# Expert rows added onto the tokens' rows by accumulating indirect DMAs, the last stage without gathers, logits by quarters

### What does this kernel compute?

```python
def _moe(x, gate_w, w1, w2):                  # T = 4096 tokens, D = 512, 8 experts, top 2
    capacity = int(CAP_FACTOR * T * TOP_K / N_EXPERTS)            # 1280 rows an expert
    logits = x_flat @ gate_w
    probs = jax.nn.sigmoid(logits)
    _, sel = jax.lax.top_k(probs, TOP_K)
    w_topk = jnp.take_along_axis(probs, sel, axis=1)
    w_topk = w_topk / (jnp.sum(w_topk, axis=-1, keepdims=True) + 1e-06)
    ...                                       # rank of each pick within its expert
    scatter_idx = jnp.where(valid, slot, N_EXPERTS * capacity)
    padded = jnp.zeros((N_EXPERTS * capacity + 1, D), x.dtype).at[scatter_idx].set(x_rep)
    h = jax.nn.gelu(jnp.einsum('ecd,edf->ecf', padded_x, w1), approximate=False)
    out_padded = jnp.einsum('ecf,efd->ecd', h, w2).reshape(N_EXPERTS * capacity, D)
    out_rep = jnp.where(valid[:, None], out_padded[gather_idx], 0.0)
    out_w = out_rep * w_topk.reshape(-1)[:, None]
    return out_w.reshape(T, TOP_K, D).sum(axis=1).reshape(B, S, D)
src = x + _gqa(x, qw, qb, kw, kb, vw, vb, ow, ob)
src = _rmsnorm(src, norm1_w)
src = src + _moe(src, gate_w, w1, w2)
return _rmsnorm(src, norm2_w)                 # the caller adds its own residual, x1
```

### What does the change do?

Each row sent to an expert becomes 528 elements long and carries the token's number, its two experts and their two weights behind its 512 values; rows of the table that stay empty carry the numbers of 512 spare rows. In the expert stage VectorE works out each row's weight from these, multiplies the rows of a finished tile by it on their way out of PSUM, and an indirect DMA adds the tile onto the tokens' rows in `src_d`; these DMAs wait for one another. The last stage loads the sums and x1, without gathers; four of eight chunks of x1 are loaded at the end of the expert stage, into the buffers of the raw weights. In the attention stage the logits are computed as four quarters of the contraction on four column groups of TensorE, copied out, and summed by four further matmuls; `SR` has two buffers, and four of the eight sends of a chunk go into the next chunk's time. Loops over experts on three engines are written out.

```diff
             def logits(c, at, rows_read):
                 bank = take(at)
                 pe.wait_ge(a_read, rows_read)
-                for t in range(TT):
-                    for k in range(DK):
-                        last = nc.tensor.matmul(ps_a[:, bank, t * E:(t + 1) * E], srT[:, t, k, :], gw[:, k, :], start=(k == 0), stop=(k == DK - 1))
+                for k in range(DK):
+                    last = nc.tensor.matmul(ps_a[32 * k:32 * (k + 1), bank, :], gw[:, k, :], srT[:, :, k, :], start=True, stop=True)
+                last.then_inc(a_mm, 1)
+
+            def logits_summed(c, at, quarters_read):
+                bank = take(at)
+                pe.wait_ge(a_read, quarters_read)
+                for t in range(TT):
+                    last = nc.tensor.matmul(ps_a[:, bank, t * E:(t + 1) * E], sq[:, t * P:(t + 1) * P], fold[:], start=True, stop=True)
                 last.then_inc(a_mm, 1)
...
-    SENDS = {(3, 0): (0,), (3, 1): (1,), (3, 2): (2,), (3, 4): (3,), (3, 5): (4,), (3, 6): (5,), (3, 7): (6,), (3, 9): (7,)}
+    SENDS = {(3, 1): 0, (3, 3): 1, (3, 5): 2, (3, 7): 3}
+    LATE_SENDS = {(0, 1): 4, (0, 3): 5, (0, 5): 6, (0, 7): 7}
...
-        SR = s.sb("SR", [P, TT, D])
+        SR = s.sb("SR", [P, 2, TT, DX])
...
-            def store(e, b, t):
-                n = FIRST[b] + t
-                hold(pool, y_out, NT * e + n + 1)
-                pool.dma_start(ye_v[bass.ds(e, 1), :, n:n + 1, :].rearrange("a p t d -> p (a t d)"), YE[:, n % 2, :]).then_inc(y_st[n % 2], 16)
+            def add_rows(e, b, t):
+
+                n = NT * e + FIRST[b] + t
+                pool.wait_ge(meta_made, META * (NB * e + b + 1))
+                if n > 0:
+                    pool.wait_ge(y_added, 16 * n)
+                hold(pool, y_out, n + 1)
+                nc.gpsimd.indirect_dma_start(out=src_rows, out_offset=bass.IndirectOffsetOnAxis(ap=token[:, b, t:t + 1].bitcast(U32), axis=0),
+                                             in_=YE[:, n % 2, :], in_offset=None, compute_op=ALU.add).then_inc(y_added, 16)
...
-                    if not first or n >= 2:
-                        dve.wait_ge(y_st[n % 2], 16 * (NT // 2 * e + n // 2))
-                    nc.vector.tensor_copy(YE[:, n % 2, :], ps_y[:, n % 2, :]).then_inc(y_out, 1)
+                    if NT * e + n >= 2:
+                        dve.wait_ge(y_added, 16 * (NT * e + n - 1))
+                    dve.wait_ge(meta_made, META * (NB * e + b + 1))
+                    nc.vector.tensor_scalar(YE[:, n % 2, :], ps_y[:, n % 2, :], weight[:, b, t:t + 1], None, ALU.mult).then_inc(y_out, 1)
...
-                sp.dma_start(SR[:, i, :, :], src_d[c].rearrange("(t p) d -> p t d", p=P)).then_inc(sr_in[i], 16)
-                sp.dma_start(X1[:, i, :, :], x1_d[c].rearrange("(t p) d -> p t d", p=P)).then_inc(x1_in[i], 16)
+            def load(c):
+                sp.dma_start(SR[:, c, :, :], src_d[c].rearrange("(t p) d -> p t d", p=P)).then_inc(sr_in[c], 16)
+
+            for c in range(PRE):
+                load(c)
+            for c in range(PRE, NC):
+                load(c)
+                sp.dma_start(X1[:, c - PRE, :, :], x1_d[c].rearrange("(t p) d -> p t d", p=P)).then_inc(x1_in[c - PRE], 16)
...
-                        nc.gpsimd.indirect_dma_start(out=YG[:, c % YB, t, k, :], out_offset=None, in_=ye_d,
-                                                     in_offset=bass.IndirectOffsetOnAxis(ap=slots[:, c, k, t:t + 1].bitcast(U32), axis=0)).then_inc(yg_in[c % YB], 16)
...
-                        nc.vector.scalar_tensor_tensor(rows[:, t, :], YG[:, c % YB, t, k, :], wts[:, c, k, t:t + 1], rows[:, t, :],
-                                                       ALU.mult, ALU.add).then_inc(added, 1)
```

More of the change, by code:

```diff
@@ L34 @@
 E, F = 8, 1024
+TOKEN, EXPERTS, WEIGHTS, DX = D, D + 1, D + 3, D + 16
 CAP = int(1.25 * N * 2 / E)
-KEEP = 1
+PRE = 4
 NEG = -9e15
@@ L701, in slots @@
                 for pos, what in enumerate(ORDER[g][kt]):
-                    if what in "ORLK" and first or what == "M" and last and g == KV - 1 or what in "BVD":
+                    if what in "ORLNK" and first or what == "M" and last and g == KV - 1 or what in "BVD":
                         continue
@@ L843, in store_src, with body @@
                 hold(sr_made, TT * c + TT)
[L844 to L851, removed]
+                sp.dma_start(src_d[c].rearrange("(t p) d -> p t d", p=P), SR[:, c % 2, :, 0:D]).then_inc(src_st, 16)
+            def body(c, first=False, last=False):
                 nxt = None if last else (c + 1)
@@ L860, in body @@
                         store_src(c - 1)
-                    if g == 3 and not first:
-                        store_slots(c - 1)
                     if not (last and g == KV - 1):
@@ L873, in _ @@
             sp.dma_start(norm_row[:], over_rows(norm1)).then_inc(const_in, 16)
-            sp.dma_start(gw[:], gate_w.rearrange("(k p) e -> p k e", p=P)).then_inc(const_in, 16)
+            sp.wait_ge(dve_const, 1)
+            sp.dma_start(gw[:, :, 0:E], gate_w.rearrange("(k p) e -> p k e", p=P)).then_inc(const_in, 16)
             for g in range(1, KV):
                 load(0, g)
-            zeros = SR[:].rearrange("p t d -> p (t d)")
+            zeros = SR[:, 0].rearrange("p t d -> p (t d)")
             xe_rows = xe_d.rearrange("(n p r) d -> n p (r d)", p=P, r=ZR)
             maxima_to(0, 1)
-            hold(zero_made, 1)
+            hold(zero_made, 3)
+            sp.dma_start(src_d[NC].rearrange("(t p) d -> p t d", p=P), SR[:, 0, :, 0:D]).then_inc(zero_st, 16)
             body(0, first=True)
-            body(1, second=True)
-            for i in range(2, NC - 1):
+            for i in range(1, NC - 1):
                 body(i)
             body(NC - 1, last=True)
-            load_y(NC - 1, False)
+            load_y(NC - 1)
             store_src(NC - 1)
-            store_slots(NC - 1)
-            for sem in (src_st, slot_st, wt_st, y_in):
+            for sem in (src_st, y_in):
                 sp.wait_ge(sem, 16 * NC)
             sp.wait_ge(sent, 16 * 2 * TT * NC)
-            sp.wait_ge(zero_st, 16 * NZ)
+            sp.wait_ge(zero_st, 16 * (NZ + 1))
         @block.gpsimd
@@ L902, in _ @@
                 nc.gpsimd.memset(ecap[:, e:e + 1], float(e * CAP)).then_inc(const_made, 1)
-            pool.wait_ge(const_made, 3 + 2 * E)
+            pool.wait_ge(const_made, 4 + 2 * E)
             nc.gpsimd.affine_select(out=before[:], in_=ones[:], compare_op=ALU.is_gt, fill=0.0, base=0,
                                     pattern=[[1, P]], channel_multiplier=-1).then_inc(const_made, 1)
+            nc.gpsimd.iota(number[:, 0, :], [[P, TT]], base=0, channel_multiplier=1).then_inc(numbered, 1)
+            nc.gpsimd.iota(number[:, 1, :], [[1, ZR]], base=N, channel_multiplier=ZR).then_inc(numbered, 1)
+            pool.wait_ge(numbered, 2)
+            nc.gpsimd.tensor_copy(token[:], number[:, 0, :]).then_inc(numbered, 1)
+            nc.gpsimd.tensor_tensor(fold[:], ident[:, 0:E], ident[:, 32:32 + E], ALU.add).then_inc(fold_made, 1)
+            for k in range(2, DK):
+                pool.wait_ge(fold_made, k - 1)
+                nc.gpsimd.tensor_tensor(fold[:], fold[:], ident[:, 32 * k:32 * k + E], ALU.add).then_inc(fold_made, 1)
+            pool.wait_ge(zero_made, 2)
+            nc.gpsimd.tensor_copy(SR[:, 0, :, TOKEN], number[:, 1, :]).then_inc(zero_made, 1)
             pool.wait_ge(const_in, 48)
@@ L1016, in body @@
                         if (g, n) in SENDS:
-                            send(c - 1, SENDS[g, n])
+                            send(c - 1, (SENDS[g, n],))
+                        if (g, n) in LATE_SENDS and c > 1:
+                            send(c - 2, (LATE_SENDS[g, n],))
             body(0, first=True)
@@ L1172, in project_out @@
                     dve.wait_ge(y_in, 16 * c + 16)
-                nc.vector.tensor_tensor(SR[:, t, :], ps_a[:, bank, :], SR[:, t, :], ALU.add).then_inc(a_read, 1)
+                nc.vector.tensor_tensor(SR[:, c % 2, t, 0:D], ps_a[:, bank, :], SR[:, c % 2, t, 0:D], ALU.add).then_inc(a_read, 1)
             def rows_out(c, t, at):
@@ L1178, in rows_out, with quarters_out @@
                 nc.vector.tensor_copy(srT[:, t, :, :], ps_a[:, bank, :].rearrange("p (k n) -> p k n", k=DK)).then_inc(a_read, 1)
+            def quarters_out(c, at):
+                count, bank = at
+                dve.wait_ge(a_mm, count + 1)
+                nc.vector.tensor_copy(sq[:], ps_a[:, bank, :]).then_inc(a_read, 1)
             def choose(c, at):
@@ L1359, in rows_transposed @@
                 for k in range(DK):
-                    last = nc.tensor.transpose(ps_a[:, bank, k * P:(k + 1) * P], SR[:, t, k * P:(k + 1) * P], ident[:])
+                    last = nc.tensor.transpose(ps_a[:, bank, k * P:(k + 1) * P], SR[:, c % 2, t, k * P:(k + 1) * P], ident[:])
                 last.then_inc(a_mm, 1)
@@ L1484, in phase_experts @@
         w2l = s.sb("w2l", [P, FK, D], F32R)
-        XE = s.sb("XE", [P, 2, WB, D])
```

(98 more changed lines are left out.)

158 lines of the change are left out of this document (80 added, 78 removed).

### What does the profiler show before the change?

The page is one execution under the profiler, slowest core; times in us unless marked ns, Lnnn a source line. Parts: engine busy times, 40 slices in busy tenths (PEclk is TensorE's granted clock), DMA queues, the critical chain, the costliest instruction groups (busy, mean ns, idle before and its releaser), DMA issues. The chain is left out here.

```text
span 3556.2 us, 47058 instructions
## 1 busy us (share of the span) xinstructions
PE 3164.5 (89%) x16936; PEld 2047.9 (58%) x16936; DVE 2184.4 (61%) x3738; ACT 1615.2 (45%) x3252; POOL 2012.8 (57%) x912
## 2 busy tenths in 40 slices
PE   5877799999999999999999999975999999999900
PEld 4665444554454554544544545434999999999900
DVE  5776788778687778777787877712333333333245
ACT  2332166656555556555565655543334433333311
POOL 2342099879889889889798898871000000000064
PEclk7998599999999999999999999986999999999955
DMA  3443634222222213121121211003222222222066
GB/s 103 154 161 138 167 103 135 59 42 52 49 44 51 49 34 78 22 60 51 31 60 41 54 43 34 13 27 141 72 72 90 78 87 71 94 88 72 27 242 212
DMA packets 199217, 284.62 MB, mean 80 GB/s; under 512 B 86295, under 2 KB 91415, under 8 KB 196485
## 3 DMA queue, kind: packets, MB, share of 16 engines
q1 hardware_dynamic: 176720, 221.11, 21.8%
q0 software_dynamic: 16640, 51.77, 4.0%
q10 hardware_dynamic: 5685, 9.49, 0.7%
HBM read 169.17 MB, written 115.41 MB: 80 GB/s over the span
## 5 line engine op out<-in xcount | busy, mean ns | idle before, releaser
L1132 DVE TENSOR_REDUCE p_mxp<-p_ps_a 128x1 f32<-128x512 f32 x2048 | 1282.0, 681 | 251.7 <-PE p_ps_a L1308 238.5
L1052 ACT ACTIVATE p_PR<-p_ps_b 128x512 f32<-128x512 f32 x2048 | 1065.5, 603 | 787.0 <-PE p_ps_b L1322 773.4
L924 POOL TENSOR_TENSOR p_PP<-p_PP,p_PR 128x2048 f32<-128x2048 f32 x224 | 1026.7, 4583 | 37.8 <-ACT p_PR L1052 14.8
L1308 PE MATMUL p_ps_a<-p_KS,p_QS 96*128 96x512 f32 x2048 | 837.7, 441 | 33.9 <-DMA p_KS<-kh_d 17.0
L1322 PE MATMUL p_ps_b<-p_QS,p_KS 98*128 98x512 f32 x2048 | 761.7, 419 | 6.8 <-ACT p_PR L1052 5.9
L920 POOL TENSOR_TENSOR p_PP<-p_PR 128x2048 f32<-128x2048 f32 x128 | 586.8, 4584 | 214.6 <-ACT p_PR L1052 190.2
L1308 PEld LDWEIGHTS p_ps_a<-p_KS,p_QS 96*128 96x128 f32 x2048 | 391.0, 195 | 476.8 <-DVE p_mxp L1132 311.5
L1561 POOL DMA_DIRECT2D ye_d<-p_YE x80 | 43.3, 541 | 897.8 <-DVE p_YE L1670 897.8
L1328 PE MATMUL p_ps_pv<-p_PR,p_VS 128*32 128x512 f32 x4096 | 525.3, 614 | 0.0
L1322 PEld LDWEIGHTS p_ps_b<-p_QS,p_KS 98*128 98x128 f32 x2048 | 391.8, 192 | 204.6 <-ACT p_PR L1052 119.2
L1606 ACT ACTIVATE p_hf<-p_ps_h 128x384 f32<-128x384 f32 (+1 forms) x256 | 112.0, 438 | 558.6 <-PE p_ps_h L83 553.1
(11 more groups left out here) (169 smaller groups left out, 3398.1 us busy)
## 6 DMA issues: line engine op xcount, KB each, us to landing
p_w_raw<-in_L_ffn_w SPq DMA_DIRECT2D x16, 2048.0 KB, 8.6
xe_d<-p_SR SPq DMA_DIRECT2D x20, 1024.0 KB, 9.3
ye_d<-p_YE POOLq DMA_DIRECT2D x80, 256.0 KB, 2.3
p_QS<-qh_d SPq DMA_DIRECT2D x64, 256.0 KB, 3.9
p_KS<-kh_d SPq DMA_DIRECT2D x64, 256.0 KB, 6.7
p_XE<-xe_d SPq DMA_DIRECT2D x16, 768.0 KB, 7.2
p_X<-in_x SPq DMA_DIRECT2D x8, 1024.0 KB, 7.4
x_d<-p_x SPq DMA_DIRECT2D x8, 1024.0 KB, 4.5
```

Source lines behind the costliest of these rows:

```text
L924: nc.gpsimd.tensor_tensor(PP[:, buf, :, :], PP[:, buf, :, :], PR[:, tile_at(u, tile), :, :], ALU.add).then_inc(add_made, 1)
L1052: nc.scalar.activation(PR[:, tile_at(u, kt), j, :], ps_b[:, n % BK, :], ACT.Exp, scale=SCALE).then_inc(ex_made, 1)
L1132: nc.vector.reduce_max(mxp[:, a // (S // CH), a % (S // CH):a % (S // CH) + 1], ps_a[:, bank, :], AXX).then_inc(a_read, 1)
L1308: nc.tensor.matmul(ps_a[:, bank, :], QS[0:96, g, j, t * P:(t + 1) * P], KS[0:96, g, kb * CH:(kb + 1) * CH], start=True, stop=True).then_in ...
```

### How long did it take before?

| what | value |
|---|---|
| time, median of three runs | 3558.53 us |
| profiled execution: its own time | 3558.09 us |
| profiled execution: span | 3556.2 us |
| busy: PE, DVE, POOL, ACT | 89%, 61%, 57%, 45% |
| HBM read and written | 169.17 and 115.41 MB |
| packets on the software queue (q0) | 16640, 51.77 MB |

### What was expected?

The prediction took the last stage as bound by transfers and TensorE as full or nearly full in the expert and attention stages. It summed 3558 less 78 less 5 to 3475 us, range 3440 to 3530.

### What happened to the run time?

Change in run time: -3.6%.

The changed kernel takes 3426.43 us, the median of four runs (3421.5 to 3431.9), against 3556.72 us for the kernel before: a ratio of 0.9635, interval 0.9614 to 0.9656. Its profiled execution spans 3425.8 us, 130.4 us less than before. Three instants split this: GpSimd's first operation of the expert stage, VectorE's start on the last row tile, and the end of the span.

The account below looks back on a forecast made before the run.

Parts of the forecast that it names:

- bound by transfers, 21 MB at 287 GB/s are 73 us: Last stage: transfers alone bind it; the 21 MB left after the change take 73 us at 287 GB/s.
- 7 + 9 + 73 + 5 = 94 us: Kernel end: last add lands 7 us, stage switch up to 9, transfers 73, tail 5.
- in the attention stage I count 5 us: Attention stage: rewritten logits save perhaps 1.5 us a chunk, half given back to extra copy and PSUM turn; 5 us in all.
- TensorE should not wait in the expert stage: Expert stage: adds land in 7 to 9 us, row tiles average 10.6 us apart, two buffers carry a burst of three.
- The feared case: Expert stage: 80 serial adds of 14 us need 1120 us, some 200 too many; end near 3680 us; one in ten.

### Why was the prediction wrong?

The direction was right, the size was not: forecast 3475 us with 3440 to 3530, measured 3426.4. The gain was 130 us, not 83: the attention stage gave some 50 us more than its term, the last stage some 17 more, and the expert stage, which had no term, took 18 back and so hid part of the miss.

The main cause of the outcome is the last stage: 93 of the 130 us between the two traces. It no longer gathers 16.8 MB, no longer sums on VectorE (5.4 us a chunk), loads half of x1 earlier, and has a buffer for every load. Two runs split it. In the kernel before, with nothing but the loads issued at once into buffers of their own, the stage fell from 162.2 to 124.4 us and the kernel to 0.990 of its time. In the changed kernel with its loads held back as with two buffers the stage took 80.4 instead of 68.0 us. So the larger part, 56 to 82 us by the order in which one counts, is the removed work, and 12 to 38 us are the freed loads. How the removed work divides among gathers, sums and x1 was not tried.

The step "bound by transfers, 21 MB at 287 GB/s are 73 us" failed in its premise. Before, VectorE waited 8.0 to 12.0 us for the loads of five chunks, each issued only after its last pass on an earlier chunk had ended: a chain with one chunk's loads in flight. In the first 20 us, with gathers running ahead, the DMA engines were 0.96 busy at 349 GB/s; from 3434 us on 0.69 at 234 GB/s. The 0.83 at 287 GB/s is a mean over full and half-empty stretches, so I priced the bytes with a rate that the chain had held down. With the loads issued at once and nothing else changed, the kernel before moved 347 to 387 GB/s with the same bytes; the changed kernel moved 356 and then 407. The Trainium skill, "DMA: Bandwidth & Descriptors", section "Measured (HBM→SBUF, 128 partitions, SWDGE, issued from GpSimd)", gives 341 GB/s for a transfer of 1 MB and 425 for 16 MB on a single busy core. These are loads issued from GpSimd; the trace's 356 and 407 GB/s, from loads and stores of 1 MB that SyncE and ScalarE issued and that ran side by side, lie between the two. The whole stretch from the last row tile's DMA to the end was forecast as 7 + 9 + 73 + 5 = 94 us and took 77.2: 9.2 for landing and switch together, 68.0 for the stage.

The step "in the attention stage I count 5 us" failed, and by the most. Up to the expert stage the changed kernel gained 55 us. I costed the logits by TensorE's own time and did not look at what followed them. That own time was right: 3.63 us before and 1.06 and 0.95 after make 1.6 us a chunk, against 1.5 forecast. Before, TensorE's granted clock fell to half for 3.4 to 6.8 us twice a chunk, thirteen times between 460 and 2300 us, and after the change never in that stretch. One fall came behind the sixteen narrow matmuls, or while they ran, and then they took up to 5.1 us: with these put back alone the kernel took 31 us more, and the fall was back. The other came at the chunk's head, where GpSimd, full with sums of 4.6 us and eight sends of about 1.15 us in one quarter, was late and TensorE waited 2.9 us: with the eight sends put back together alone the kernel took 30 us more, and that wait and that fall were back while the clock around the logits held. The two overlap, because GpSimd carries a delay from the logits to the chunk's head: with the old logits alone TensorE waited 0.6 to 1.1 us at four of six chunk heads, and its clock fell there too. Undone alone the two cost 4.7 and 5.1 us a chunk, together 8.3. So the later sends, which the second row buffer allows and which the forecast gave no term at all, were worth as much as the logits. The granted clock stood at 0.50 or 1.00 in every record here, at nothing between. The Trainium skill, "TensorE: Matmul & The Clock Gate", section "What's actually happening", names two states, 1.2 and 2.4 GHz, and the trace agrees.

The step "TensorE should not wait in the expert stage" was right: TensorE was busy for all of 720 us, and the adds landed in 4.6 us in the median, less than the 7 to 9 estimated. The feared case, 80 adds of 14 us one after another, did not come; single adds took up to 19.2 us, and the waits for them, 90.5 and 39.0 us in all, stayed on GpSimd and VectorE. Still the stage became 18 us longer, which I had as nothing, and 17 of these lie in TensorE's own matmuls: 13.4 us in the second product, whose matmuls start 234 ns apart instead of 227, and 3.7 in the first. The 234 ns stand before the first add was issued and where no other engine works, so the adds are not the cause. The new buffers moved the operands 64 bytes further, modulo 2048 (worked out from the order of the buffers). With unused bytes that put the rows back, the stretch of 902.5 us that holds both products became 893.9 (885.3 before), and the kernel took 9 to 12 us less; but 6.7 of these 8.5 us came back in the first product, and the second kept a pitch of 233 ns. Putting the weights' offset back too changed nothing more. So where buffers lie matters, and what slowed the second product is open.

### What carries over to other kernels?

A DMA share of 0.7 to 0.8, as here, need not be a bandwidth limit; look in the timeline for queued loads. If each load is issued when the consumer finishes, count loads in flight and free them before pricing bytes. Ask for the granted clock in every stage that TensorE bounds, and for each fall look at what stood before it: here a short run of narrow matmuls, or one wait for a helper engine, cost its own time and the slow stretch after it. An engine that is 90% busy beside the bottleneck, as GpSimd was here, deserves an even load: spreading eight short DMA issues over two quarters was worth as much as the rewritten matmuls.

### What did the runs show of the hardware?

Where buffers lay in the on-chip memory changed the time of matmuls: with 1984 unused bytes a partition ahead of the rows and all else equal, the first product's matmuls took 419.6 us instead of 426.3, at the full clock. Matmuls with 512 moving columns, each with its own weight load, started every 227 ns in the kernel before, every 234 in the changed one and every 233 with those unused bytes; what sets this is not shown; it is no work of the other engines, since the 234 ns also stand in a stretch of 2 us in which these did nothing. An indirect DMA that adds, 128 rows of 2 KB, cost 1.54 us of GpSimd's issue, where the plain indirect send cost 0.99 us, and landed 4.3 us after its issue at best and 19.2 us at worst. Sixteen matmuls with 8 moving columns, 3.63 us at the full clock in otherwise dense work, brought the clock down to half in each of seven chunks; the same products as wide matmuls on four column groups and four narrow ones, 1.06 and 0.95 us, in none.
